# Projection as one sequence of 32 steps, with the first attention unit's row maxima beside its later steps

### Which function is being tuned?

```python
# x: (4, 1024, 256) float32, H = 16 heads of 16, E = 8 experts, top 2
xn = _layernorm(x, axis=-1)
# attention
q = jnp.einsum('bld,dhe->blhe', x, Wq)
k = jnp.einsum('bld,dhe->blhe', x, Wk)
v = jnp.einsum('bld,dhe->blhe', x, Wv)
a = jnp.einsum('bqhd,bkhd->bhqk', q, k) / Dh ** 0.5
a = jnp.where(mask, a, NEG_INF)          # causal
a = jax.nn.softmax(a, axis=-1)           # needs the maximum of every row
o = jnp.einsum('bhqk,bkhd->bqhd', a, v)
# experts
logits = xf @ router_w.T
probs = jax.nn.softmax(logits, axis=-1)
topw, topi = jax.lax.top_k(probs, K)
order = jnp.lexsort((-fw, fe))           # per expert, by falling weight
keep = rank < capacity                   # capacity 1280 of 4096 tokens
```

### Which lines change?

- The 32 projection steps are one sequence. On TensorE a step is: the next step's query or key product, a round of the search, row tiles, one value tile, and in some steps a second round.
- Steps 0 to 7 have no round: VectorE makes their low parts between the links of its routing chain. The 30 rounds go to steps 8 to 31, two in every fourth step. TensorE sums the marks themselves (four matmuls of 64 columns), VectorE reduces the sums; GpSimd makes `grown`.
- The low parts of the tokens (`xlo`) move from GpSimd to VectorE.
- The stacks of units 0 and 1 live in memory that exists during the projection; their idle rows are filled by DMA, and their data are loaded once step 8's store is issued and the first two chunks have landed.
- Unit 0's 48 row tiles and maxima are spread over steps 13 to 31 with three score banks, and its maxima are turned and stored before the attention block. That block starts with unit 1's 16 tiles.

```diff
--- before.py
+++ after.py
...
+def load_term(eng, g, u, stack, side, n, sem):
+
+    part = TERMS[n][side]
+    i, q = u // QUADS, u % QUADS
+    for a in range(2):
+        eng.dma_start(stack[GROUP * a + IDLE + n * DH:GROUP * a + IDLE + (n + 1) * DH, :, :].bitcast(F32),
+                      g.qk_parts[side, part, 4 * DH * q:4 * DH * (q + 1), bass.ds(i * L, L)].rearrange(
+                          "(h a d) t -> a d h t", a=2, d=DH)[a]).then_inc(sem, 16)
+
+
...
+def score_tile(nc, bank, stack, t):
+
+    h, qt, half = TILES[t]
+    k0 = half * BANK
+    wide = max(min(BANK, (qt + 1) * P - k0), NARROW)
+    part, pair = rows_of(h, IDLE + STACK)
+    return nc.tensor.matmul(bank[:, 0:wide], stack[0][part, pair, qt * P:(qt + 1) * P],
+                            stack[1][part, pair, k0:k0 + wide], start=True, stop=True)
+
+
+def tile_max(nc, g, bank, rowmax, t):
+
+    h, qt, half = TILES[t]
+    width = min(BANK, (qt + 1) * P - half * BANK)
+    place = (h % 2) * PAIRS + h // 2
+    top, bank = rowmax[:, half, place, qt:qt + 1], bank[:, 0:width]
+    if half * BANK + width == (qt + 1) * P:
+        return nc.vector.tensor_tensor_reduce(out=bank, in0=bank, in1=g.causal[:, BANK - width:BANK], scale=1.0,
+                                              scalar=-3e38, op0=ALU.add, op1=ALU.max, accum_out=top)
+    return nc.vector.tensor_reduce(top, bank, AX.X, ALU.max)
+
+
...
+        FIRST_ROUND = 2 * MC
+        LOAD_AFTER = 2 * MC
+        FIRST_TILE_AT = 3 * MC + 1
+        STEPS_ALL = 2 * B * MC
+        FILLS = 7 + E
         HALF_BITS = BITS // 2
-        assert BITS == 2 * HALF_BITS and BITS <= 2 * B * MC
+        assert BITS == 2 * HALF_BITS
+        EARLY_ROUND, LATE_ROUND = {}, {}
+        for k in range(FIRST_ROUND, STEPS_ALL):
+            EARLY_ROUND[k] = len(EARLY_ROUND) + len(LATE_ROUND)
+            if k % MC == 0:
+                LATE_ROUND[k] = len(EARLY_ROUND) + len(LATE_ROUND)
+        assert len(EARLY_ROUND) + len(LATE_ROUND) == BITS
+
+        def scale_of(m):
+            return DH ** -0.5 if m < KC else 1.0
+
+        def tiles_at(k):
+            steps = STEPS_ALL - FIRST_TILE_AT
+            n = k - FIRST_TILE_AT
+            return range(NTILE * n // steps, NTILE * (n + 1) // steps) if n >= 0 else ()
 
...
+                def load_stacks():
+
+                    for half in range(2):
+                        sp.wait_ge(stored[half], PRIME + 16 * (MC + 1))
+                    for u in range(2):
+                        for n in range(len(TERMS)):
+                            for side in range(2):
+                                load_term(sp, g, u, g.stack[u][side], side, n, g.first_in[u])
+
...
+                sp.wait_ge(turned_done, PRIME + 2 * B)
+                sp.wait_ge(xn_kept, PRIME + 2 * B)
+                for u in range(2):
+                    for side in range(2):
+                        for a, part in enumerate(idle_parts(g.stack[u][side])):
+                            for col in range(0, PAIRS * L, 4 * D):
+                                sp.dma_start(part[:, col:col + 4 * D].bitcast(F32),
+                                             zeros[GROUP * a:GROUP * a + IDLE, :]).then_inc(g.first_set[u], 16)
+                    for row in one_rows(g.stack[u][1]):
+                        sp.dma_start(row, g.ones).then_inc(g.first_set[u], 16)
                 for i in range(0, B):
                     for s in range(2):
                         n = i * 2 + s
@@ -253,9 +373,13 @@
                             sp.wait_ge(lo_done, PRIME + n * MC + m + 1)
                             sp.dma_start(g.qk_parts[m // KC, :, (m % KC) * P:(m % KC + 1) * P, chunk(i, s)].rearrange(
                                 "r p t -> p r t"), parts[s][:, m, :, :].bitcast(F32)).then_inc(stored[s], 16)
-                        sp.wait_ge(v_kept, PRIME + n + 1)
+                            if n * MC + m == LOAD_AFTER:
+                                load_stacks()
...
+                sp.wait_ge(max_copied, PRIME + 1)
+                store_max(sp, g.maxturned, g.stack[0][0], g.first_max_in)
...
-                def low_rows(n, i, s, c):
-                    pool.wait_ge(xhi_done, PRIME + n + 1)
-                    nc.gpsimd.tensor_tensor(xlo[s][:, c, :], turned_all[:, c, chunk(i, s)], xhi[s][:, c, :].bitcast(F32),
-                                            ALU.subtract).then_inc(xlo_done, 1)
...
+                for r in range(BITS):
+                    pool.wait_ge(trial_done, PRIME + r + 1)
+                    nc.gpsimd.tensor_scalar(grown[:, :], trial[:, :], 2.0, -0.5, ALU.mult, ALU.add).then_inc(grown_done, 1)
...
+                def query_key(k):
+                    n, m = k // MC, k % MC
+                    if m == 0:
+                        pe.wait_ge(xlo_done, PRIME + (n + 1) * KC)
+                    pe.wait_ge(wlo_done, PRIME + m // KC + 1)
+                    pe.wait_ge(lo_done, PRIME + k - 1)
                     cols = slice((m % KC) * P, (m % KC + 1) * P)
                     for c in range(KC):
-                        mm = split_product(nc, qk[m % 2][:, :], (whi[:, m // KC, c, cols], wlo[:, m // KC, c, cols]),
-                                           (xhi[s][:, c, :], xlo[s][:, c, :]), c == 0, c == KC - 1)
+                        mm = split_product(nc, qk[k % 2][:, :], (whi[:, m // KC, c, cols], wlo[:, m // KC, c, cols]),
+                                           (xhi[n % 2][:, c, :], xlo[n % 2][:, c, :]), c == 0, c == KC - 1)
                     mm.then_inc(qk_done, 1)
 
-                def body(i, s, more):
-                    n = i * 2 + s
-                    pe.wait_ge(xlo_done, PRIME + (n + 1) * KC)
-                    query_key(n, s, 0)
-                    for m in range(MC):
-                        if n * MC + m < BITS:
-                            pe.wait_ge(trial_done, PRIME + n * MC + m + 1)
-                            nc.tensor.matmul(counted[:, :], ones[:, :], count[:, :], start=True, stop=True).then_inc(count_done, 1)
-                        if m < MC - 1:
-                            query_key(n, s, m + 1)
-                        if m == 0:
-                            pe.wait_ge(v_kept, PRIME + n)
-                        for t in VALUES[m]:
-                            for c in range(KC):
-                                cols = slice(t * P, (t + 1) * P)
-                                mm = split_product(nc, vps[:, t, :], (xhi[s][:, c, cols], xlo[s][:, c, cols]),
-                                                   (whi[:, 2, c, :], wlo[:, 2, c, :]), c == 0, c == KC - 1)
-                            if t == TPC - 1:
-                                mm.then_inc(v_done, 1)
-
-                pe.wait_ge(wlo_done, PRIME + 3)
+                def count_round(r):
+                    pe.wait_ge(trial_done, PRIME + r + 1)
+                    for n in range(NT // PIECE):
+                        mm = nc.tensor.matmul(counted[:, :, :], ones[:, :], over[:, :, n * PIECE:(n + 1) * PIECE],
+                                              start=n == 0, stop=n == NT // PIECE - 1)
+                    mm.then_inc(count_done, 1)
+
+                def values(k):
+                    n, t = k // MC, k % MC
+                    if k == 0:
+                        pe.wait_ge(wlo_done, PRIME + 3)
+                    if n and t % 2 == 0:
+                        pe.wait_ge(v_kept, PRIME + 2 * n - 1 + t // 2)
+                    for c in range(KC):
+                        cols = slice(t * P, (t + 1) * P)
+                        mm = split_product(nc, vps[:, t, :], (xhi[n % 2][:, c, cols], xlo[n % 2][:, c, cols]),
+                                           (whi[:, 2, c, :], wlo[:, 2, c, :]), c == 0, c == KC - 1)
+                    if t % 2:
+                        mm.then_inc(v_done, 1)
+
+                def row_tile(t):
+                    if t == 0:
+                        pe.wait_ge(g.first_in[0], 16 * LOADS)
+                        pe.wait_ge(g.first_set[0], 16 * FIRST_SETS)
+                    pe.wait_ge(max_done, PRIME + t - len(score) + 1)
+                    score_tile(nc, score[t % len(score)], g.stack[0], t).then_inc(score_done, 1)
+
                 pe.wait_ge(filled, PRIME + FILLS)
-                rows(pe, body)
+                query_key(0)
+                for k in range(STEPS_ALL):
+                    if k + 1 < STEPS_ALL:
+                        query_key(k + 1)
+                    if k in EARLY_ROUND:
+                        count_round(EARLY_ROUND[k])
+                    for t in tiles_at(k):
+                        row_tile(t)
+                    values(k)
+                    if k in LATE_ROUND:
+                        count_round(LATE_ROUND[k])
+                pe.wait_ge(max_step, PRIME + MAXSTEPS)
+                nc.tensor.transpose(max_place, g.maxparts[:, :, :, :].rearrange("p r h t -> p (r h t)").bitcast(F32),
+                                    g.ident[:, :]).then_inc(max_turned, 1)
 
...
+                high_weights(0)
```

(87 more changed lines are left out.)

### What does the profiler show before the change?

One profiled execution on the slowest core, in us unless ns is written; L12 is line 12 of the kernel. 1 busy time (PEld: TensorE's weight loads), 2 busy tenths in 40 slices (PEclk: granted clock), 3 DMA queues, 4 the chain that ended last, 5 costly groups with the idle time before them and its releaser, 6 DMA issues. The chain is left out here.

```text
span 1347.0 us, 22715 instructions
## 1 busy us (share of the span) xinstructions
PE 1219.1 (91%) x8036; PEld 902.3 (67%) x8036; DVE 967.0 (72%) x2415; ACT 704.4 (52%) x1443; POOL 337.6 (25%) x396
## 2 busy tenths in 40 slices
PE   6699399899999999999699999999987789999997
PEld 6677353333333333333499999999977768888886
DVE  7788598799999999980164556555663668888873
ACT  3344517687788777886353545354533433333332
POOL 0023202365664122321001000000040644443110
PEclk9999659899999999996699999999989889999999
DMA  8067841455556634511325423452332512222100
GB/s 302 7 236 270 220 85 23 88 102 112 125 112 112 163 58 75 83 22 29 121 71 188 167 67 136 172 179 84 111 133 80 146 42 70 68 68 67 32 17 32
DMA packets 83569, 143.96 MB, mean 107 GB/s; under 512 B 12788, under 2 KB 48502, under 8 KB 83456
## 3 DMA queue, kind: packets, MB, share of 16 engines
q1 hardware_dynamic: 76640, 127.98, 33.8%
q0 software_dynamic: 6144, 13.65, 4.0%
q10 hardware_dynamic: 672, 0.89, 0.5%
HBM read 92.68 MB, written 52.30 MB: 108 GB/s over the span
## 5 line engine op out<-in xcount | busy, mean ns | idle before, releaser
L1078 ACT ACTIVATE probs<-scoreT 128x512 f32<-128x512 f32 (+3 forms) x768 | 329.0, 495 | 113.1 <-PE scoreT L1021 103.5
L966 PE MATMUL score<-kst,qst 62*128 62x512 f32 (+2 forms) x768 | 263.1, 432 | 21.1 <-DMA kst<-qk_parts 19.5
L1021 PEld LDWEIGHTS scoreT<-qst,kst 64*128 64x128 f32 x768 | 129.7, 193 | 216.4 <-ACT probs L1078 200.7
L1021 PE MATMUL scoreT<-qst,kst 64*128 64x512 f32 (+2 forms) x768 | 251.2, 422 | 19.8 <-ACT probs L1078 18.6
L1117 DVE CUSTOM_DVE_ANT_0 score<-score,queue 128x128 f32<-128x128 f32 (+3 forms) x512 | 241.2, 508 | 31.9 <-PE score L966 30.8
L1121 DVE TENSOR_REDUCE rowmax<-score 128x1 f32<-128x512 f32 x256 | 172.5, 684 | 11.0 <-PE score L966 9.6
L1000 PE MATMUL outps<-probs,vst 128*17 128x512 f32 (+3 forms) x1536 | 169.6, 515 | 6.2 <-POOL probs L915 3.1
L915 POOL TENSOR_SCALAR_AFFINE_SELECT probs<-probs 128x512 f32<-128x512 f32 x128 | 81.5, 637 | 301.7 <-ACT probs L1078 301.5
L966 PEld LDWEIGHTS score<-kst,qst 62*128 62x128 f32 x768 | 132.7, 196 | 35.5 <-DMA kst<-qk_parts 20.0
L1522 DVE TENSOR_TENSOR hlo<-hidden,hhi 128x320 fp32r<-128x320 f32 x128 | 79.6, 622 | 76.3 <-ACT hhi L1463 76.3
L1463 ACT CAST hhi<-hidden 128x320 fp32r<-128x320 f32 x128 | 58.9, 460 | 132.8 <-DVE hidden L1518 132.8
(11 more groups left out here) (290 smaller groups left out, 3145.1 us busy)
## 6 DMA issues: line engine op xcount, KB each, us to landing
qk_parts<-parts SPq DMA_DIRECT2D x32, 512.0 KB, 2.8
qst<-qk_parts SPq DMA_DIRECT2D x96, 128.0 KB
kst<-qk_parts SPq DMA_DIRECT2D x90, 128.0 KB
fresh<-in_L_ffn_wg SPq DMA_DIRECT2D x8, 1024.0 KB, 7.0
fresh<-in_L_ffn_wu SPq DMA_DIRECT2D x8, 1024.0 KB, 9.1
raw<-in_L_ffn_wd SPq DMA_DIRECT2D x8, 1024.0 KB, 11.7
queues<-zeros SPq DMA_DIRECT2D x10, 512.0 KB, 6.9
queue<-queues SPq DMA_DIRECT2D x8, 640.0 KB, 4.8
```

The lines of the kernel that those rows point to most:

```text
L966: nc.tensor.matmul(bank[:, 0:wide], qst[u % STACKS][part, pair, qt * P:(qt + 1) * P], kst[u % STACKS][part, pair, k0:k0 + wide], start=Tru ...
L1021: nc.tensor.matmul(place(u, m)[:, low:BANK], kst[u % STACKS][part, pair, j * P:(j + 1) * P], qst[u % STACKS][part, pair, qc * BANK + low:( ...
L1078: nc.scalar.activation(probs[s % 3][:, h, off:BANK], place(u, m)[:, off:BANK], ACT.Exp).then_inc(exp_done, 1)
```

### What were the times without the change?

| what | value |
|---|---|
| median of 3 runs | 1341.48 us (1337.07 to 1348.8) |
| profiled execution, its own time | 1349.08 us |
| its span | 1347.0 us |
| PE busy | 1219.1 us (91%) |
| DVE busy | 967.0 us (72%) |
| ACT busy | 704.4 us (52%) |
| POOL busy | 337.6 us (25%) |

### What happened to the run time?

Run time went down by 1.6%.

| | before | after |
|---|---|---|
| median of 4 runs | 1339.33 us (1337.07 to 1348.8) | 1321.98 us (1310.65 to 1327.52) |
| ratio, 95% interval | | 0.9844 [0.9804, 0.9884] |
| profiled execution, time / span | 1349.08 / 1347.0 us | 1327.52 / 1325.7 us |
| PE / DVE / ACT / POOL busy | 1219.1 / 967.0 / 704.4 / 337.6 us | 1211.4 / 949.7 / 689.3 / 321.7 us |

The account below looks back on a forecast made before the run. Bound by two serial stretches: TensorE idle for VectorE's routing chain, then for stack loading and clearing, with unit 0's tiles at VectorE's pace. 1341 - 23, less 2 to 3 us for waits, gains about 20: 1321 us (1309 to 1337).

Parts of the forecast that it names:

- The later stages: Behind the attention block's start: predicted to shift unchanged, with nothing counted for the clock drop at the idle gap.
- The steps beside the routing chain: Projection steps 0 to 7 run beside VectorE's chain; step 8 begins near 76 us, where before it began near 87.
- Steps 13 to 31 at 3.5 us each, 67 us: Late projection: VectorE carries some 60 us, TensorE about as much; with mutual waiting 3.5 us a step, 67 us.
- 2 to 3 us for waits on stacks and stores: Deduction from the 23 us gained by the attention block's transposed tiles, leaving a gain of about 20 us.
- The change of block: Between projection and attention block: about 7 us, without loads or clearing, before 8 us for unit 1's 16 tiles.
- the turning of the maxima: End of the projection: it ends near 155 us, and near 159 with the first maxima turned.
- The way to the other side: Steps 13 to 31: score tiles wait for maxima, VectorE for counts; 5.3 us each, 34 us more, 1355 us.

### Why was the prediction right, and where its terms were off?

The prediction was 1321 us (1309 to 1337), a gain of about 20 us. Measured was 1321.98 us, 0.9844 [0.9804, 0.9884] of the time before. Its mechanism held, but some of its terms were well off and made up for each other, so that the total is partly luck.

**The main cause.** The attention block's first exponential starts 17.2 us earlier (181.65 instead of 198.82 us), for two reasons that the runs separate. First, what is left of the change when stack loads and row tiles are both put back behind the last step: the steps in one sequence, begun beside VectorE's routing chain, with the round's new form and idle rows cleared by DMA. Then that instant is at 191.81 us, 7.0 us ahead of the kernel before. In the changed kernel, putting the low parts of steps 0 to 7 back behind the chain moved the instant 6.2 us later; the round's form and the clearing were not tested by themselves. Second, unit 0's row tiles beside steps 13 to 31, which need stacks loaded early: tiles and loads together bring it from 191.81 to 181.65 us, 10.2 us. Early loads without early tiles bring nothing (192.05 us). The rest of the kernel carries the shift to the end: 18.2 us in the steady part of the attention block, 21.3 us between the two profiled spans.

**The later stages: not quite as said.** The prediction let them shift unchanged. The shift grew from 18.4 us (copies of outputs at 617.83 and 599.43 us) to 22.9 us (631.17 and 608.26 us) where the granted TensorE clock fell: to 0.50 in the stretch from 620 to 625 us of the kernel before, while it was 1.00 from 602 to 606 us of the changed kernel, at the same work. Later stages gave some of that back. No run shows that the change itself moved this fall. Two variants (row tiles behind the last step, once with the loads early and once with them behind it too) whose first exponentials lay 0.2 us apart ended 4.4 us apart, so the last 3 us count as scatter.

**The steps beside the routing chain: right.** The prediction put step 8 near 76 us instead of 87 and step 13 at 88 us. Measured: 75.76 us instead of 88.83, and 87.70 us. What it didn't see is how much of that lead would be lost again. With the eight low parts put back behind the chain, step 8 came 12.0 us later but the first exponential only 6.2 us later.

**Steps 13 to 31 at 3.5 us each, 67 us: right for the engines, wrong for the changed kernel.** They took 74.9 us (87.70 to 162.56). With unit 1's loads moved behind step 24 they took 65.1 us, and TensorE's last product of the projection ended at 156 us, where the prediction had 155; in the changed kernel it ended at 166.5. TensorE and VectorE were busy 9.80 and 9.54 of 10 us past the stalls, so the picture of two engines sharing the work was sound; its bookkeeping missed the DMA queue.

**The step that failed: 2 to 3 us for waits on stacks and stores.** It is the term of the sum that was mis-sized, and the prediction worked it out from no row. TensorE waited 7.1 us for the first stack, and ScalarE 9.5 us for a store at step 16, which held TensorE up for 4.3 us (ScalarE's wait of 3.9 us at step 8 cost next to nothing). Moving half of the 24 loads behind step 24 moved the first exponential from 181.65 to 171.27 us, so some 10 us went to these waits and the low clock behind them. The ratio went from 0.9844 [0.9804, 0.9884] to 0.9769 [0.9708, 0.983]. The loads ran at 136 GB/s with a DMA share of 1.04, while the stores of 128 partitions reached 382 GB/s at 1.03 and the kernel's first loads, into 128 partitions, 364 GB/s at 1.09, and loads and stores stand in one queue: step 9's low part was finished at 81.3 us and its store was issued at 95.41 us, behind the loads. The Trainium skill, "SBUF — State Buffer", section "Door 1: The DMA port swizzle (why `[64,N]` ≈ `[32,N]`)", states that a transfer's rate depends on how many of the 16 SBUF ports its partitions reach, at 27.2 GB/s a port for large transfers. By its formula a load into partitions 14 to 29 reaches five, an estimate of 136 GB/s, and the trace's 136 GB/s agrees; no run here varies the partitions alone. The Trainium skill, "DMA: Bandwidth & Descriptors", section "Anatomy of one DMA — SWDGE (gpsimd) path", says, in its account of a DMA issued by GpSimd, that any semaphore wait is made on the issuing sequencer before dispatch. The trace agrees for SyncE: it issued nothing from 79.7 to 83.0 us, while step 9's store stood behind the loads that waited, and the twelve loads then went out one after the other.

**The change of block: an offsetting miss, and luck.** The prediction allowed 7 us between the turned maxima and unit 1's first tile. The maxima were turned by 169.1 us and the tile started at 173.43, 4.3 us later. The block then started without loads or clearing, as said, and unit 1's 16 tiles took the 8 us that the prediction gave them. So the steps ended 11.5 us later than said (166.5 against 155), the turning of the maxima and the change of block gave back 4 us (2.6 and 4.3 us against 4 and 7), and the first exponential stood at 181.65 us, where the prediction had 175. So the shift was 17.2 us and not 23. The sum deducted 2 to 3 us of that gap for waits, and the 3 us of scatter in the later stages covered most of what was left. The total was met more closely than its parts.

**The way to the other side didn't occur.** It had TensorE and VectorE waiting for each other at 5.3 us a step. From step 20 on a step with its tiles took 3.2 us (127.17 to 162.56 us for eleven). With all tiles moved behind the last step, steps 16 to 31 took 38.8 us; with 35 tiles beside them 49.5 us, so 0.31 us a tile instead of 0.48 alone.

### What carries over to other kernels?

When a change moves loads into a stage that also stores, read that stage's DMA share first: here it was 6 and 7 tenths in the two slices of the projection before the change, which left little room, and a burst of narrow loads holds wide stores behind it in the same queue. Load only what the overlapped work needs first and put the rest where the share is low; here half of the loads, moved, gave 10.4 us. Where early work needs early loads, test the loads alone too: here they gave nothing alone, and 10.2 us with the row tiles.

### What did the runs show of the hardware?

- A full DMA share doesn't mean a full rate. At a share of 1.03 to 1.04 the same 16 engines moved 382 GB/s in stores of 128 partitions and 136 GB/s in loads of 16. It isn't the direction: loads of 128 partitions moved 364 GB/s at a share of 1.09.
- Small fills are not free. With 24 DMAs of 57 KB or less spread between the stores of steps 0 to 7 instead of ahead of them, the stack loads began at 86.12 instead of 83.00 us, and the first exponential came 1.1 us later (2.1 us counted from step 0).
- Each stall cost clock as well. The granted TensorE clock was 0.69 in the stretch from 90 to 100 us and 0.71 in that from 110 to 120 us, both of which hold a wait, and 1.00 from 140 to 150 us; the engine had been waiting before each fall. Behind the first wait, from 97 to 101 us, it was 0.50, the lower of the two levels (1.2 of 2.4 GHz), and products of 512 columns followed each other every 0.42 to 0.43 us instead of 0.22 to 0.24.
- The clock also fell with TensorE busy. In the kernel before it was 1.00 from 616 to 618 us and 0.50 from 620 to 625 us, and TensorE was busy for 7.84 of the 8 us from 612 to 620 us. In the changed kernel the same work still ran at 1.00.
